# Two graph layers on one core: three residual tiles, the second norm's root by logarithm and exponential, second stack a graph ahead, first graph's entry reordered

## The diff under test

The residual gets three tiles: `xin` takes the load, `x1` the sums, `xo` the result that is stored. The load is issued in step 4 of the graph's own body; the store is issued by SyncE between the copies of the third and fourth heads' stacks of the next body. The second norm's `(var + eps)^-0.5` is found by ScalarE as `exp(-0.5 ln(var + eps) + ln ROOT)` and refined by one Newton step on VectorE instead of a seed and three. The first norm's scaling moves from VectorE to GpSimd. The second group's queries and keys (`qk1`) are made and stacked in the body before, and `v0` moves to the last two steps. At the entry the norm and its split precede the weights' scales, the first four weight splits and the value weight's scale stand later, and the four last weights load in two parts around the third group's stack. The second softmax's low half moves a step earlier.

```diff
 DENSE = [
@@
     ["al"],
-    ["v0a"],
+    ["qk1a"],
     ["hw1"],
-    ["v0b", "av0"],
-    ["av1", "qk1a"],
-    ["ot0", "qk1b"],
+    ["qk1b", "av0"],
+    ["v0a", "av1"],
+    ["v0b", "ot0"],
 ]
...
+LATE = {1: ("wk1_t", "wq1_t"), 2: ("wo", "w1")}
...
@@ SyncE
+                if cur and not prev:
+                    load_late(1)
                 if cur:
-                    stack_heads(1, t)
                     stack_heads(2, t)
+                if cur and not prev:
+                    load_late(2)
+                if prev and started(p - 1):
+                    store(p - 1)
+                if cur:
                     stack_heads(3, t)
                 if nxt:
                     stack_heads(0, n)
-                if nxt and not cur:
-                    for name in LOADS[EARLY // 2:]:
-                        for half in range(2):
-                            load_raw(sp, name, half)
-                if prev:
-                    sp.wait_ge(final, count(p, 2, 1))
-                    sp.dma_start(out_v[p, :, :, :], x1[:]).then_inc(stored, 16)
+                    stack_heads(1, n)
+
+            def store(b):
+                sp.wait_ge(final, count(b, 2, 1))
+                sp.dma_start(out_v[b, :, :, :], xo[:]).then_inc(stored, 16)
@@ ScalarE
+            nc.scalar.preload_act_table_set("natural_log_exp_and_others")
...
+            def root(b):
+                act.wait_ge(var_ok[1], count(b, 1, 0))
+                nc.scalar.activation(newton[1][:, 0, :], meanvar[1][:, :, 1], ACT.Ln,
+                                     bias=eps[:, 0:1]).then_inc(logged, 1)
+                act.wait_ge(logged, count(b, 1, 0))
+                nc.scalar.activation(rstd[1][:], newton[1][:, 0, :], ACT.Exp,
+                                     bias=log_root[:, 0:1], scale=-0.5).then_inc(rooted, 1)
...
-                if prev:
-                    if started(p - 1):
-                        act.wait_ge(stored, count(p - 1, 16, 15))
-                    act.dma_start(x1[:], x_v[p, :, :, :]).then_inc(x1_in, 16)
                 for s in range(HEADS):
+                    if cur and s == XIN_STEP:
+                        if prev:
+                            act.wait_ge(x1_ok, count(p, 1, 0))
+                        act.dma_start(xin[:], x_v[t, :, :, :]).then_inc(x1_in, 16)
...
+                    if s == VAR2 and prev:
+                        root(p)
@@ VectorE
-                step(nc.vector.tensor_scalar(v, meanvar[1][:, :, 1], EPS, None, ALU.add))
-                step(nc.vector.tensor_scalar(y.bitcast(i32), v.bitcast(i32), -0.5,
-                                             float(RSQRT_SEED), ALU.mult, ALU.add))
-                for _ in range(NEWTON_ROUNDS):
...
+                dve.wait_ge(rooted, count(b, 1, 0))
+                step(nc.vector.scalar_tensor_tensor(out=a, in0=y, scalar=-1.0, in1=y,
+                                                    op0=ALU.mult, op1=ALU.mult), 0)
+                step(nc.vector.scalar_tensor_tensor(out=c, in0=meanvar[1][:, :, 1], scalar=EPS,
+                                                    in1=a, op0=ALU.add, op1=ALU.mult), 1)
+                step(nc.vector.scalar_tensor_tensor(out=y, in0=c, scalar=1.5 / ROOT, in1=y,
+                                                    op0=ALU.add, op1=ALU.mult), 2)
...
                 elif name.startswith("av"):
                     dve.wait_ge(mm["av"], count(b, 2, k))
-                    nc.vector.scalar_tensor_tensor(out=x1[:, k, :], in0=src[:],
+                    if k == 0 and started(b - 1):
+                        dve.wait_ge(stored, count(b - 1, 16, 15))
+                    nc.vector.scalar_tensor_tensor(out=xo[:, k, :], in0=src[:],
                                                    scalar=undo_final[:, 0:1], in1=x1[:, k, :],
...
-                    if s == NORM1 and cur and later:
-                        normalise(0, xa, xa, n + 1)
...
                     if nxt and not cur and s == step_of("h1_1"):
+                        for c in range(FIRST):
+                            split_low(c)
+                    if nxt and not cur and s == step_of("qk0"):
                         for half in range(2):
                             raw_top("wv", half, 0)
                         find_scale(1, 2, 1, pv)
@@ GpSimd
+            def first_normalise(b):
+                pool.wait_ge(nstep[0], count(b, NSTEPS[0], NSTEPS[0] - 1))
+                settle(pool, pool_settled)
+                for q in range(QT):
+                    nc.gpsimd.tensor_scalar(xa[:, q, :], xa[:, q, :], minus_mean[:, q:q + 1],
+                                            rstd[0][:, q:q + 1], ALU.add, ALU.mult
+                                            ).then_inc(normed[0], 1)
...
                     if s == X1_STEP and prev:
+                        if started(p - 1):
+                            pool.wait_ge(final, count(p - 1, 2, 1))
                         pool.wait_ge(x1_in, count(p, 16, 15))
                         for q in range(QT):
-                            last = nc.gpsimd.tensor_tensor(x1[:, q, :], x1[:, q, :], out_bias[:],
+                            last = nc.gpsimd.tensor_tensor(x1[:, q, :], xin[:, q, :], out_bias[:],
                                                            ALU.add)
```

More of the change, by code:

```diff
@@ L1 @@
+import math
 import concourse.bass as bass
@@ L20 @@
 E_LIFT = 2.0 ** 13
-NSTEPS = (3 + 4 * NEWTON_ROUNDS, 2 + 3 * NEWTON_ROUNDS)
+NSTEPS = (4 + 4 * NEWTON_ROUNDS, 3)
+ROOT = 0.5 ** (1.0 / 3.0)
 DENSE = [
@@ L71 @@
 AL_STEP = step_of("al")
-STATS1, VAR1, NORM1 = (7, 9), 9, 12
+STATS1, VAR1, NORM1 = (8, 9), 9, 12
 VAR2, NORM2 = 4, 5
-X1_STEP, KEEP_STEP, FAR_STEP = 1, 3, 10
+X1_STEP, XIN_STEP, KEEP_STEP, FAR_STEP = 1, 4, 3, 10
 SPARE = [tile(name) for name in ORDER if tile(name) in ("hw0", "hw1", "g0", "g1", "al", "av0")]
@@ L164, in two_layers @@
         x1 = sb("x1", [P, QT, DIM], f32)
+        xin = sb("xin", [P, QT, DIM], f32)
+        xo = sb("xo", [P, QT, DIM], f32)
         adj_in = sb("adj_in", [P, QT, NODES], i32)
@@ L199, in two_layers @@
         rstd = [sb(f"rstd{n}", [P, QT], f32) for n in (1, 2)]
+        minus_mean = sb("minus_mean", [P, QT], f32)
+        eps = sb("eps", [P, 1], f32)
+        log_root = sb("log_root", [P, 1], f32)
         newton = [sb(f"newton{n}", [P, 3, QT], f32) for n in (1, 2)]
@@ L238, in two_layers @@
         far_ok = sem("far_ok")
+        const_ok, logged, rooted = sem("const_ok"), sem("logged"), sem("rooted")
         head_ok = sem("head_ok")
@@ L309, in _, with load_late @@
                     load_raw(sp, name, half)
+            def load_late(g):
+                for name in LATE[g]:
+                    for half in range(2):
+                        load_raw(sp, name, half)
             def stack_heads(g, b):
@@ L338, in body @@
                     stack_heads(0, n)
-                if nxt and not cur:
-                    for name in LOADS[EARLY // 2:]:
-                        for half in range(2):
-                            load_raw(sp, name, half)
-                if prev:
-                    sp.wait_ge(final, count(p, 2, 1))
-                    sp.dma_start(out_v[p, :, :, :], x1[:]).then_inc(stored, 16)
+                    stack_heads(1, n)
+            def store(b):
+                sp.wait_ge(final, count(b, 2, 1))
+                sp.dma_start(out_v[b, :, :, :], xo[:]).then_inc(stored, 16)
             sweep(sp, body)
+            store(BATCH - 1)
             sp.wait_ge(stored, 16 * BATCH)
@@ L553, in body @@
                         scores(s + AHEAD, t)
-                    elif nxt and s + AHEAD >= HEADS:
+                    elif cur and nxt:
                         scores(s + AHEAD - HEADS, t + 1)
@@ L566, in body @@
                     if nxt and not cur and s == step_of("h1_1"):
+                        find_scale(0, 2, pv)
+                    if nxt and not cur and s == step_of("qk0"):
                         find_scale(1, 1, pv)
+                    if nxt and not cur and s + AHEAD >= HEADS:
+                        scores(s + AHEAD - HEADS, t + 1)
             for name in ORDER:
                 assert len({bank_before(name, t) for t in range(2, BATCH - 2)}) == 1
-            find_scale(0, 2, pv)
             sweep(pe, body)
@@ L578, in split_high @@
                 nc.scalar.activation(high, src, ACT.Copy, scale=by).then_inc(w_high, 1)
-            act.wait_ge(scaled, 1)
-            for c in range(FIRST):
-                split_high(c)
             def exponentials(u, b):
@@ L697, in body @@
                     if nxt and not cur and s == step_of("h1_1"):
+                        act.wait_ge(scaled, 1)
+                        for c in range(FIRST):
+                            split_high(c)
+                    if nxt and not cur and s == step_of("qk0"):
                         act.wait_ge(scaled, 2)
@@ L709, in body @@
                         act.dma_start(xa[:], x_v[n + 1, :, :, :]).then_inc(xa_in, 16)
+            act.wait_ge(const_ok, 2)
```

(63 more changed lines are left out.)

## The computation

```python
h = jnp.maximum(_layernorm(x, axis=-1), 0.0)
x = x + _L0_gnn_ref(h, adj, Wq, bq, Wk, bk, Wv, bv, Wo, bo)   # 16-head attention, masked by adj
h = jnp.maximum(_layernorm(x, axis=-1), 0.0)
x = x + _L1_gnn_ref(h, adj, weight, wq, wk)                   # one softmax over relu(q k^T) * adj
```

```python
# _L0_gnn_ref
scores = jnp.einsum('bhqd,bhkd->bhqk', q, k) * scale
scores = jnp.where(mask[:, None] == 0, -jnp.inf, scores)
attn = jax.nn.softmax(scores, axis=-1)
out = jnp.einsum('bhqk,bhkd->bhqd', attn, v)
return out.transpose(0, 2, 1, 3).reshape(b, s, D_MODEL) @ Wo + bo
# _L1_gnn_ref
alpha = jnp.einsum('bno,bmo->bnm', feature @ wq, feature @ wk)
alpha = jax.nn.softmax(jnp.maximum(alpha, 0.0) * (graph != 0), axis=1)
return jnp.einsum('bnm,bmo->bno', alpha, feature @ weight)
```

## Where the time went without the edit

| | |
|---|---|
| median of 3 runs | 1922.6 us (1919.81 to 1924.29) |
| the profiled execution's own time | 1918.12 us |
| its span | 1916.3 us |
| TensorE busy | 1779.5 us (93%) |
| VectorE busy | 1620.9 us (85%) |
| ScalarE busy | 1087.8 us (57%) |
| GpSimd busy | 452.0 us (24%) |
| mean granted clock of TensorE | 0.990 |

### Its profile

How to read it: one execution, slowest core, us unless ns; L and a number is a source line. 1 busy time by engine, 2 the same in 40 slices (tenths; PEclk the granted TensorE clock), 3 DMA queues, 4 the chain that set the end, 5 groups by cost and what they waited for, 6 DMA issues and landing times.

```text
span 1916.3 us, 53466 instructions
## 1 busy us (share of the span) xinstructions
PE 1779.5 (93%) x16817; PEld 1404.2 (73%) x16817; DVE 1620.9 (85%) x4904; ACT 1087.8 (57%) x2381; POOL 452.0 (24%) x1190
## 2 busy tenths in 40 slices
PE   3789999999999999999999999999999999999986
PEld 2557777777777777777777777777777777777763
DVE  5688888988888898888888888888888888888884
ACT  2356555656565555656566565656565656656551
POOL 1022221222122222222122222212221222222111
PEclk9899999999999999999999999999999999999998
DMA  3412122222222222222222221222222222222121
GB/s 109 139 53 77 50 84 81 81 70 78 74 58 80 84 69 78 79 59 74 79 86 67 79 79 51 82 82 71 79 79 68 65 78 85 68 79 79 44 58 39
DMA packets 195401, 142.48 MB, mean 74 GB/s; under 512 B 36000, under 2 KB 167072, under 8 KB 195360
## 3 DMA queue, kind: packets, MB, share of 16 engines
q1 hardware_dynamic: 178224, 108.93, 19.9%
q10 hardware_dynamic: 17136, 33.03, 5.5%
HBM read 57.94 MB, written 16.78 MB: 39 GB/s over the span
## 4 chain that ended last, share of the span: by engine, by line
PE 50%; DVE 28%; issue 8%; DMA 6%; ACT 5%; SPq 1%; ACTq 1%; DVEq 1%; POOL 0%; POOLq 0%
PE ring L360 34%; PE turned L425 6%; DVE probs L792 6%; DMA out_dram<-x 5%; ACT probs L588 3%; PE score L410 3%; DVE probs_t_lo L800 3%; DVE x L930 2%; DVE val L891 2%; PE ring L478 2%; PE pv L443 2%; DVE work L859 2%; DVE o_sum L813 2%; DVE xa L859 2%; DVE e_lo L951 1%
## 5 line engine op out<-in xcount | busy, mean ns | idle before, releaser
L598 ACT ACTIVATE probs_t_hi<-turned 128x512 f16<-128x512 f32 x512 | 304.7, 595 | 371.5 <-PE turned L425 336.9
L588 ACT ACTIVATE probs<-probs,least 128x256 f32<-128x256 f32 x1024 | 461.3, 503 | 10.8 <-DVE least L792 10.8
L792 DVE CUSTOM_DVE_ANT_0 probs<-score,far,undo_score 128x256 f32<-128x256 f32 x1024 | 450.5, 478 | 9.6 <-DVE far L978 9.6
L1081 POOL TENSOR_TENSOR heads_out<-o_sum,o_rcp 128x64 f32<-128x64 f32 x512 | 144.6, 303 | 1150.3 <-DVE o_sum L813 1141.1
L800 DVE TENSOR_TENSOR probs_t_lo<-turned,probs_t_hi 128x512 f16<-128x512 f32 x512 | 350.3, 684 | 50.8 <-ACT probs_t_hi L598 47.3
L425 PE MATMUL turned<-ident,probs 128*128 128x128 f32 x2048 | 311.6, 275 | 42.7 <-ACT probs L588 42.7
L425 PEld LDWEIGHTS turned<-ident,probs 128*128 128x128 f32 x2048 | 244.6, 142 | 89.1 <-ACT probs L588 53.3
L410 PE MATMUL score<-stack 128*128 128x256 f16 x1024 | 197.1, 274 | 16.4 <-DMA stack<-stage 16.4
L443 PE MATMUL pv<-val,probs_t_hi 128*128 128x65 f16 x2048 | 184.7, 191 | 4.6 <-DVE o_sum L813 2.7
L445 PE MATMUL pv<-val,probs_t_lo 128*128 128x33 f16 x2048 | 178.2, 179 | 0.0
L443 PEld LDWEIGHTS pv<-val,probs_t_hi 128*128 128x128 f16 x2048 | 157.8, 97 | 11.7 <-DVE probs_t_lo L800 5.6
(11 more groups left out here) (160 smaller groups left out, 4307.8 us busy)
## 6 DMA issues: line engine op xcount, KB each, us to landing
stack<-stage SPq DMA_DIRECT2D x2048, 32.0 KB, 1.9
x<-x_dram ACTq DMA_DIRECT2D x32, 512.0 KB, 4.4
out_dram<-x SPq DMA_DIRECT2D x32, 512.0 KB, 2.9
xa<-x_dram ACTq DMA_DIRECT2D x31, 512.0 KB, 3.7
adj_in<-adj_dram SPq DMA_DIRECT2D x32, 256.0 KB, 2.9
adjt_in<-adj_t_dram SPq DMA_DIRECT2D x32, 256.0 KB, 3.0
wq_raw<-wq_dram SPq DMA_DIRECT2D x2, 512.0 KB, 6.2
wk_raw<-wk_dram SPq DMA_DIRECT2D x2, 512.0 KB, 7.9
```

Of the source, the lines that this page charges most:

```text
L588: last = nc.scalar.activation(probs[:, u % 2, q, :], probs[:, u % 2, q, :], ACT.Exp, bias=least[:, u % 2, q:q + 1], scale=-1.0)
L598: nc.scalar.activation(pH[:, u % 2, :, :], turned[u % 2][:].rearrange("p (k n) -> p k n", k=QT), ACT.Copy).then_inc(hi["p"], 1)
L792: last = nc.vector.tensor_tensor_reduce(out=probs[:, u % 2, q, :], in0=score[u % 2][:, q * NODES:(q + 1) * NODES], in1=far[:, q, :], scale ...
L1081: last = nc.gpsimd.tensor_tensor(dst, o_sum[:, pair % 2, q:q + 3:2, :], o_rcp[:, pair % 2, q:q + 3:2].unsqueeze(2).broadcast_to([P, 2, HEAD]),
```

## Forecast, written ahead of the run

TensorE was taken as the bound, with only its 137 us of idle time to gain. The sum was 1922.6 - 34 (store's stall) - 8 (VectorE) - 10 (entry) - 2 (exit) = 1868.6 us; 80% range 1848 to 1892.

## On the chip

New time over old: 0.9585, so faster.

The changed kernel takes 1842.66 us (median of 4 runs, 1841.63 to 1843.87), the kernel before 1923.09 us in the same comparison: a ratio of 0.9585, 95% interval 0.9568 to 0.9601, so 80.4 us less. The mean granted clock of TensorE is 0.991 in the trace of after, against 0.990, so the clock has next to no share in it.

A forecast was written before the change was run, and what follows sets the result against it.

The forecast's parts named there:

- only TensorE's idle time is for sale: Whole kernel: TensorE is busy for 1779.5 of 1916.3 us, so at most its 137 us of idle time can be gained.
- the store's stall: Second head, once a graph: separate tiles end TensorE's 1.23 us wait, saving 1.1 us over 31 graphs, 34 us.
- what stays is about 0.1 us: Second head: the part of TensorE's 1.23 us wait per graph expected to remain with three tiles.
- The early second stack: Second heads' stack: the 12.3 us wait at the entry goes; no gain in the loop was counted.
- The cost that the prediction feared from the late value product: Last two heads: late value split plus a ScalarE delayed by the root cost TensorE 2.2 us per graph, giving 1937 us.
- The relief of VectorE: Both norms: shorter root and moved passes are mostly worth nothing; half of the values' low half wait counted, 8 us.
- The one wait that was counted: TensorE's 0.5 us wait for the values' low half, behind the second norm's chain: half of its 15.8 us saved.
- The first norm on GpSimd: First norm: two 570 ns VectorE passes move to mostly idle GpSimd, whose 512-column pass was priced at 1269 ns.
- The root on ScalarE: Second norm: eleven VectorE steps of 161 ns become three on VectorE and two on ScalarE.
- Entry and exit: Entry: stack wait and query product's wait shrink, part comes back, 10 us counted; exit: residual and root, 2 us.
- What was named as the price: Entry, first graph: VectorE must read the output weights, which now load later, after the third stack; part comes back.

## Afterwards

### Why the prediction was wrong

Forecast were 1868 us in a range of 1848 to 1892, measured were 1842.66 against 1923.09: the direction held, the gain was 80.4 us instead of some 55. What failed above all is one step: that VectorE, since it does not bound the kernel, gives back almost nothing when it is relieved (8 us were counted, 27 to 29 measured). With it failed the bound that only TensorE's idle time is for sale: of the 74.2 us by which the two traces differ, 56.7 came out of its idle time (136.8 to 80.1 us) and 17.5 out of time that the profile shows as busy.

**The main cause.** A graph's loop body has 16 steps, one for each head, numbered from 0. TensorE issues matmuls nearly all the time, and each graph it was held up at five of these steps; the change shortens all five, and a graph takes 2.15 us less (54.30 instead of 56.45 us), which is 66.7 us of the 74.2 us by which the traces differ. The largest is the store's stall at the second head (step 0, 1.05 us less). The other four (steps 1, 5, 6 and 13, together 1.06 us less) are waits of 0.2 to 0.7 us for something late on VectorE.

**The store's stall, forecast at 34 us.** It was read rightly: ScalarE waited for the output to leave the one residual tile, and TensorE for ScalarE. With three tiles alone in the kernel before, the time fell by 26.5 us (1922.33 to 1895.82). The term was sized wrongly both ways. From start to start the stall cost 1.39 us a graph and not the 1.23 of its row, and 0.18 of it stayed, not 0.1. But 0.30 us came back one step later: the transposes of the finished heads then waited for GpSimd, which waited for a sum on VectorE. So the tiles alone gave 0.92 us a graph (56.45 to 55.53 us) and not 1.1. The prediction's "what stays is about 0.1 us" looked only at ScalarE's next work, and not at who else had time only because of the stall.

**The early second stack, forecast at nothing in the loop.** Making and stacking the second group's queries and keys (`qk1`) a graph ahead, added to the tiles, took off another 13.1 us (1882.72), 8.4 of them in the loop. In the loop it was not the copies that mattered: with the tiles alone no score waited for the stack in a steady graph. Moving `qk1` two to three steps forward took its 0.87 us of low halves from ahead of that sum on VectorE, the value's 0.69 us took their place, and steps 0 and 1 together fell by 0.27 us. The cost that the prediction feared from the late value product is real and small: step 0 is 0.16 us longer in this kernel, and not 2.2 us.

**The relief of VectorE, forecast at 8 us.** The one wait that was counted did shrink as counted: the wait for the values' low half in step 6 fell from 15.8 to 7.9 us over the span. The miss is in what was put at nothing. Put back alone into the changed kernel, the second norm's long Newton chain cost 13.3 us (1855.95) and the first norm's two passes 10.0 us (1852.66). Two changed orders on VectorE, which the prediction passed over (the sum of the last heads now stands ahead of the next graph's first low half, and the second norm's statistics are gathered ahead of the mask), are worth some 4 us: with both put back the kernel took 1848.09 us. These three are 27 to 29 us against the 8 forecast, and this is most of the miss. The busy share misled. VectorE was 85% busy and had slack on average, but at four steps of a graph (1, 5, 6 and 13) a result that TensorE needs next stood behind work that it didn't. The long chain delayed the second norm's scaling and behind it the values' low half, the two passes delayed the low halves of the second layer's features and of its softmax. And the waits of steps 1, 5 and 13 were missing from the list of waits: products start 0.11 us apart but are shown as 0.27 us long, so a matmul's shown end covers about 0.16 us of each wait.

**The first norm on GpSimd.** The prediction priced its pass at 1269 ns, from the bias add with two tensor inputs; the scaling has one, and took 768 ns. The Trainium skill, GPSIMD Engine Reference, section "Elementwise — side-by-side cycle accounting", gives 1.8 cycles per element for a tight loop, 768 ns for 512 elements, and about 2.6 for two inputs; the trace agrees with the first (768 ns). The second would give 1109 ns for 512 elements at the 1.2 GHz of that page, an estimate from the page; the bias add took 1275 ns in the changed kernel, and the measurement decides. The wrong price changed no term of the sum, as GpSimd had the idle time for either (28% busy with the passes on it).

**The root on ScalarE.** The logarithm and the exponential took 0.30 us each and nothing stands between them and the softmax's exponentials in the timeline. The Trainium skill, ScalarE: Activation LUTs, section "Table sets: the hidden batching unit", says that one set holds both functions; the trace agrees, with 0.33 us from the start of one to the start of the other (947.72 and 948.05 us).

**Entry and exit, forecast at 12 us.** By the traces 7.5 us: 2.0 up to the first copy of the mask (`far`), which comes once a graph, 0.9 at the exit, the rest in the first three graphs. The wait for the stack fell from 16.4 to 3.9 us, and the first query product starts 5.1 us earlier (25.37 instead of 30.48 us), against some 6 forecast; of these only 2.0 are left at the first copy of `far`. What was named as the price stands in the trace, though whether it costs TensorE time is not shown. VectorE's waits in the changed kernel from 40 to 115 us (total us, times, longest us) show 6.7 us for the output weight in the first graph:

```profile
DVE tops L761 <- DMA wo_raw<-wo_dram: 6.7, 1, 6.7
```

**What adds up, and what stays open.** By medians: tiles 26.5, early stack 13.1, root 13.3, first norm 10.0, orders 5.4, together 68.3 of 80.4 us. Of the 12 us left, 5.6 lie in the loop and belong to no part alone: a graph takes 55.26 us with tiles and early stack and 54.30 in the changed kernel, 0.96 us less, but the root, the first norm and the orders put back singly cost 0.38, 0.26 and 0.14 us, which is 0.78. Most of the missing 0.18 us is in step 5, which takes 4.66 us with both the old order and the long chain, 4.50 with the long chain alone and 4.37 with the old order alone. The other 6 or 7 us are the entry's new order, what the parts do outside the loop only together, and the scatter of the medians; the entry was not run by itself, so this share is not settled. The medians of the kernel before scatter by 2.4 us between the comparisons (1920.71 to 1923.09 us), so the sum is no finer than that.

### What to carry to other kernels

For an engine that sets the pace, measure each wait from instruction start to instruction start against the same spot without a wait, and multiply by the loop; a list of idle times leaves out the short ones, and here three places of the loop whose waits had no row gave 0.82 of the 2.15 us a graph. A second engine at 85% is not "off the path" because it has idle time on average: ask, at each result that the first engine needs, what stands ahead of it in the second engine's order, and move or shed that. When a large stall goes, look one step further for the next result that only had time because of it; here the sum of the last heads took back 0.30 of 1.2 us until the work ahead of it on VectorE was moved.

### What the runs showed that was not expected

- Two-column work on VectorE costs by its count: eleven chained steps took 2.14 us in the kernel before (the last starts 1.98 us after the first, at 936.86 us, and lasts 0.16), 0.20 us a step though each is shown as 0.16 or 0.17; three take 0.55 us in the changed kernel.
- An idle gap on VectorE took up the longer chain for free until it was full: 1.6 us more of chain behind a gap of 1.15 us cost TensorE 0.38 us a graph.
- GpSimd's one-input pass over 128x512 f32 took 768 ns, the two-input add 1275 ns, VectorE's pass for the same scaling 570 ns in the kernel before: with GpSimd 28% busy, the slower engine was the better place.
